# A graph network's two stages: folding, node update, row norm, store and U as a pipeline over groups of four blocks

## What was changed

The fold goes by groups of four blocks: one transpose for both halves of the first half of `acc`, one two-pass matmul for the second, one for `present`. ScalarE takes `sum_q`'s second part and `sum_e + 1e-6` from PSUM, VectorE makes the reciprocal and the sum, GpSimd the product, the difference and the weighting with `present`, VectorE the update and the centring, ScalarE the square and the root, VectorE the sums and the inverse, GpSimd the last product and the clearing of O; each group is stored when it is ready. For U, two blocks are transposed at once (128 rows), A lies on both halves of the partitions, each half of the turned tile goes through its own A into a bank of its own, and ScalarE copies the even blocks, VectorE the odd ones. `acc` moves to the end of `big`.

```diff
+        acc = big[:, ta:ta + 2 * AN].rearrange("p (q n) -> p q n", q=2)
-        A = sb("A", [D, H, D])
+        A = sb("A", [P, H, D])
+        fold_a, fold_b = (psA, psS1), (psS, psT)
+        u_turn, u_banks = (psX, psN), ((psV, psM), (psS1, psT))
+        def copy_U(copy, u, i):
+            n = len(range(4 * u + i, min(4 * u + 4, NB), 2))
+            ps = u_banks[u % 2][i]
+            for hp in range(2):
+                for h in range(2):
+                    src_ = ps[h * D:(h + 1) * D, hp * 2 * P:hp * 2 * P + n * P]
...
+                        last = copy(to[:, i, :, :, 2 * hp + h, :], src_.rearrange("f (j w n) -> f j w n", j=2, n=GN))
 # SyncE
-            sp.wait_ge(s_x1, 1)
-            sp.dma_start(x1_dram..., x1v[:, :, :]).then_inc(s_x1d, 16)
+            for g in range(UG):
+                b0, nb = wide_of(g)
+                sp.wait_ge(s_x1, g + 1)
+                sp.dma_start(x1_dram[b0 * P:(b0 + nb) * P, :]..., x1v[:, b0:b0 + nb, :]).then_inc(s_x1d, 16)
 # GpSimd
+            def towards(g):
...
+                pool.wait_ge(g_q, g + 1)
+                last = pool.memset(O[:, b0 * P:(b0 + nb) * P], 0.0)
...
+                pool.tensor_tensor(r, r, sum_q[g % 3][:, 0:n], ALU.mult).then_inc(g_prod, 1)
+                pool.wait_ge(g_prod, g + 1)
+                pool.tensor_tensor(r, r, x_, ALU.subtract).then_inc(g_diff, 1)
+                pool.wait_ge(g_diff, g + 1)
+                pool.tensor_tensor(r3, r3, present_w[...]..., ALU.mult).then_inc(g_ratio, 1)
+            def normalise(g):
+                pool.wait_ge(g_inv, g + 1)
+                pool.tensor_tensor(x_, x_, stat[...]..., ALU.mult).then_inc(s_x1, 1)
+            for g in range(UG + 4):
+                if 0 <= g - 4:
+                    normalise(g - 4)
+                if g < UG:
+                    towards(g)
+            pool.wait_ge(s_x1d, 16 * UG)
 # VectorE
+            def take_sums(g):
+                dve.wait_ge(g_e, g + 1)
+                dve.reciprocal(ratio[g % 3][:, 0:n], sum_e[g % 2][:, 0:n])
+                dve.tensor_tensor(sum_q[g % 3]..., fold_a[g % 2]..., sum_q[g % 3]..., ALU.add)
+                dve.tensor_scalar(present_w[...], fold_b[g % 2][:, GW:GW + nb], 0.5, 1.0 - BETA, ALU.is_gt, ALU.mult).then_inc(g_q, 1)
+            def centre_first(g):
+                dve.wait_ge(g_ratio, g + 1)
+                link(dve.scalar_tensor_tensor(out=x_, in0=x_, scalar=2.0, in1=ratio[...], op0=ALU.mult, op1=ALU.add))
+                link(dve.tensor_reduce(s_, xv_, AX_X, ALU.add))
+                link(dve.tensor_scalar(m_, s_, 1.0 / D, None, ALU.mult))
+                dve.tensor_tensor(xv_, xv_, m_..., ALU.subtract).then_inc(g_mid, 1)
+            def spread_first(g):
+                dve.wait_ge(g_sq, g + 1)
+                link(dve.tensor_reduce(s_, sq1[g % 2]..., AX_X, ALU.add))
+                dve.tensor_scalar(m_, s_, 1.0 / D, 1e-5, ALU.mult, ALU.add).then_inc(g_var, 1)
+            def invert_first(g):
+                dve.wait_ge(g_dev, g + 1)
+                dve.reciprocal(stat[...], stat[...]).then_inc(g_inv, 1)
+            for g in range(UG + 3):
...
+            for u in range(UG):
+                if wide_of(u)[1] > 1:
+                    dve.wait_ge(s_up, u + 1)
+                    copy_U(dve.tensor_copy, u, 1).then_inc(s_ud, 1)
 # ScalarE
+            keep_turned(0)
+            for u in range(UG):
+                if u + 1 < UG:
+                    keep_turned(u + 1)
+                act.wait_ge(s_up, u + 1)
+                copy_U(act.copy, u, 0).then_inc(s_uc, 1)
 # TensorE
+            for g in range(UG):
+                if g > 1:
+                    pe.wait_ge(g_q, g - 1)
+                for b in range(nb):
+                    pe.transpose(fold_a[g % 2][:, b * P:(b + 1) * P], acc[:, 0, n0:n0 + P], ident[:, :])
+                    pe.matmul(fold_b[g % 2][:, b * D:(b + 1) * D], acc[:, 1, n0:n0 + P], ident[:, D:D2], start=True, stop=True)
+                    last = pe.matmul(fold_b[g % 2][:, GW + b:GW + b + 1], present[:, n0:n0 + P], ones[:, :], start=True, stop=True)
+                last.then_inc(s_fold, 1)
+            def turn_nodes(u):
+                pe.wait_ge(s_x1, u + 1)
...
+            def through_A(u):
+                pe.wait_ge(s_xTc, u + 1)
+                if u > 1:
+                    pe.wait_ge(s_uc, u - 1)
+                    pe.wait_ge(s_ud, u - 1)
+                for hp in range(2):
+                    for i in range(min(2, nb)):
+                        r = slice(i * D, (i + 1) * D)
+                        last = pe.matmul(u_banks[u % 2][i][:, hp * 2 * P:hp * 2 * P + n], A[r, 2 * hp:2 * hp + 2, :]..., xt1[u % 2][r, 0:n], start=True, stop=True)
+                last.then_inc(s_up, 1)
+            turn_nodes(0)
+            for u in range(UG):
+                if u + 1 < UG:
+                    turn_nodes(u + 1)
+                through_A(u)
```

More of the change, by code:

```diff
@@ L61, in gnn_resnorm_kernel @@
     UG = -(-NB // 4)
+    assert NB % 4 == 1
     LAST = N - (NB - 1) * P
@@ L83, in gnn_resnorm_kernel @@
         AN = NPAD + 2 * W
-        acc = big[:, 0:2 * AN].rearrange("p (q n) -> p q n", q=2)
-        t0 = 2 * AN
+        ta = (NW + 1) * P - 2 * AN
+        acc = big[:, ta:ta + 2 * AN].rearrange("p (q n) -> p q n", q=2)
+        t0 = 0
         e_sb = [big[:, t0 + k * SC:t0 + (k + 1) * SC].rearrange("p (h c e) -> p h c e", h=2, c=CPP) for k in range(S1)]
@@ L91, in gnn_resnorm_kernel @@
         src_hi = big[0:TP_, t0 + RE:t0 + 2 * RE]
-        sums = big[:, t0:t0 + NB * EW]
-        t1 = t0 + max(S1 * SC, NB * EW)
+        t1 = t0 + S1 * SC
         dst_all = big[0:TP_, t1:t1 + RE]
@@ L97, in gnn_resnorm_kernel @@
         U = big[0:D, :]
-        assert t1 + 2 * RE <= (NW + 1) * P and 3 * RE <= S1 * SC
+        assert t1 + 2 * RE <= ta and 3 * RE <= S1 * SC and NB * D <= 2 * RE
         x1 = sb("x1", [P, NB * D])
@@ L113, in gnn_resnorm_kernel @@
         wo = sb("wo", [P, D])
-        A = sb("A", [D, H, D])
+        A = sb("A", [P, H, D])
+        present_w = sb("present_w", [P, NB])
+        eps = sb("eps", [P, 1])
         O = sb("O", [P, (NW + 1) * D])
@@ L136, in gnn_resnorm_kernel @@
         idx2 = [dst_bs[:, 3 * CH + k * S2 * CPP:3 * CH + (k + 1) * S2 * CPP] for k in range(SB)]
-        assert SB * S2 * CH <= t0 and SB * S2 * CPP <= CH
+        assert SB * S2 * CH <= ta and SB * S2 * CPP <= CH
         dst_perm = big[0:TP_, t1 + RE:t1 + 2 * RE]
@@ L175, in gnn_resnorm_kernel @@
         TB = 4
+        GW = 4 * D
         TG = -(-NB // TB)
         TW = TB * D
+        sum_e = [XS[:, k * GW:(k + 1) * GW] for k in range(2)]
+        ratio = [XS[:, (2 + k) * GW:(3 + k) * GW] for k in range(3)]
+        sum_q = [XS[:, (5 + k) * GW:(6 + k) * GW] for k in range(3)]
+        sq1 = [Pm[:, k * GW:(k + 1) * GW] for k in range(2)]
+        xt1 = [PT[:, k * GW:(k + 1) * GW] for k in range(2)]
         OT = [XS[:, k * 2 * CH:(k + 1) * 2 * CH] for k in range(2)]
@@ L195, in gnn_resnorm_kernel @@
         turn_banks = (psA, psS1, psV, psM)
-        fold_banks = (psA, psS, psS1, psT)
+        fold_a, fold_b = (psA, psS1), (psS, psT)
+        u_turn, u_banks = (psX, psN), ((psV, psM), (psS1, psT))
         s_dstt, s_dsts, s_x, s_w, s_dall, s_sall, s_vst, s_vld, s_codes, s_coded = (
@@ L213, in gnn_resnorm_kernel @@
         s_max, s_pass, s_passd, s_passp, s_moved = (sem(n) for n in ("passes_known", "pass_over", "pass_summed", "pass_counted", "span_moved"))
-        s_all1, s_fold, s_foldc, s_zero = (sem(n) for n in ("sums_complete", "folded", "fold_copied", "state_zeroed"))
+        s_all1, s_fold, s_zero = (sem(n) for n in ("sums_complete", "folded", "state_zeroed"))
+        g_e, g_q, g_ratio, g_prod, g_diff, g_mid, g_sq, g_var, g_dev, g_inv = (
+            sem(n) for n in ("group_e_kept", "group_q_kept", "group_ratio", "group_product", "group_difference", "group_centred",
+                             "group_squared", "group_variance", "group_deviation", "group_inverse"))
         s_wT, s_wTc, s_A, s_Ac = (sem(n) for n in ("wT", "wT_copied", "A_done", "A_copied"))
-        s_x1, s_x1d, s_xT, s_xTc, s_up, s_uc = (
-            sem(n) for n in ("x1_ready", "x1_stored", "xT_done", "xT_copied", "U_done", "U_copied"))
+        s_eps, s_x1, s_x1d, s_xT, s_xTc, s_up, s_uc, s_ud = (
+            sem(n) for n in ("eps_set", "x1_ready", "x1_stored", "xT_done", "xT_copied", "U_done", "U_copied", "U_copied_dve"))
         turn_steps = sem("turn_steps")
@@ L238, in xs, with four, wide_of @@
             return XS[:, (slot * CPP + c) * D:(slot * CPP + c + 1) * D]
+        def four(g):
+            return slice(4 * g, min(4 * g + 4, NB))
+        def wide_of(g):
+            return 4 * g, min(4, NB - 4 * g)
+        def copy_U(copy, u, i):
[4 more added lines that the diff above has]
+                    src_ = ps[h * D:(h + 1) * D, hp * 2 * P:hp * 2 * P + n * P]
+                    if n == 2:
```

(173 more changed lines are left out.)

## What the kernel has to compute

```python
# stage 1, edges -> nodes
zmax = max(x, axis=-1)
q = 0.95 * zmax[src] * e1 + e0                    # e0, e1: the two rows of an edge
sum_q, sum_e = segment_sum(q, dst), segment_sum(e1, dst)
new = 0.2 * x + 0.8 * sum_q / (sum_e + 1e-6)
new = where(degree > 0, new, x)
x1 = layernorm(x + new)                           # between the stages
# stage 2, attention over the edges
s = (x1[dst] @ Wq) . (x1[src] @ Wk) / 8           # per head; with A = Wq Wk^T / 8, U = x1 A
p = softmax of s over the edges of one dst
out = mean over heads of segment_sum(p * (x1[src] @ Wv), dst)
return layernorm(x1 + out @ Wout)
```

## Where the time went without the edit

| what | us |
|---|---|
| median of 3 runs (lowest to highest) | 2995.58 (2989.38 to 2998.26) |
| profiled execution: its time | 2992.95 |
| profiled execution: its span | 2991.2 |
| busy TensorE matmul / weight load | 2188.7 / 1580.3 |
| busy VectorE / ScalarE / GpSimd | 1762.0 / 1316.8 / 1863.8 |
| mean granted TensorE clock | 0.704 |

### Profiler output for the unedited kernel

The page is one execution under the profiler, slowest core; times in us unless marked ns, Lnnn a source line. Parts: engine busy times, 40 slices in busy tenths (PEclk is TensorE's granted clock), DMA queues, the critical chain, the costliest instruction groups (busy, mean ns, idle before and its releaser), DMA issues.

```text
span 2991.2 us, 78102 instructions
## 1 busy us (share of the span) xinstructions
PE 2188.7 (73%) x25208; PEld 1580.3 (53%) x25209; DVE 1762.0 (59%) x5859; ACT 1316.8 (44%) x3754; POOL 1863.8 (62%) x2579
## 2 busy tenths in 40 slices
PE   0476676667738686787788877878779877879875
PEld 0455565556713454555565554655546555556655
DVE  2676766666262565555555565555555565656568
ACT  0443433343116444544444454444445454545443
POOL 1355555554114767777777777777777777777750
PEclk9988887787556867667656677566675666766577
DMA  1455555553110222212222121222221222212111
GB/s 43 148 182 166 182 164 165 166 170 116 22 27 16 42 40 42 43 36 42 43 43 42 36 47 38 43 43 43 43 43 35 43 42 42 43 35 47 38 21 23
DMA packets 175515, 197.69 MB, mean 66 GB/s; under 512 B 94963, under 2 KB 97699, under 8 KB 173025
## 3 DMA queue, kind: packets, MB, share of 16 engines
q1 hardware_dynamic: 124838, 138.90, 16.3%
q0 software_dynamic: 50048, 51.35, 9.3%
HBM read 184.87 MB, written 5.25 MB: 64 GB/s over the span
## 4 chain that ended last, share of the span: by engine, by line
POOL 33%; PE 27%; issue 20%; DVE 9%; DMA 5%; SPq 2%; ACT 2%; DVEq 1%; ACTq 0%; POOLq 0%
POOL XS L456 32%; DMA XS<-x_dram,dst_bs 5%; PE psN L1135 3%; PE psS L1281 3%; PE psM L1240 3%; PE psV L1240 3%; PE psM L1135 2%; PE psX L1126 2%; PE psV L1126 2%; PE psT L1235 1%; POOL XS L405 1%; DVE O L728 1%; DVE zm L623 1%; PE psN L1230 1%; PE psX L1230 1%
## 5 line engine op out<-in xcount | busy, mean ns | idle before, releaser
L456 POOL DMA_INDIRECT XS<-x_dram,dst_bs x1564 | 1494.9, 956 | 585.6 <-issue 444.9
L725 DVE SCALAR_TENSOR_TENSOR l_st<-l_st,alpha,rsum 64x1 f32 x782 | 170.3, 218 | 534.3 <-PE psV L1240 281.3
L1281 PE MATMUL psS<-XT,Ubuf 96*128 96x512 f32 x522 | 418.0, 896 | 19.8 <-ACT Ubuf L987 19.3
L797 DVE TENSOR_REDUCE rmax<-psS 128x1 f32<-128x512 f32 x391 | 270.4, 692 | 114.1 <-PE psS L1281 81.5
L1240 PEld LDWEIGHTS psV<-XS,PT 128*128 128x128 f32 x1568 | 287.3, 273 | 1.5 <-ACT PT L1036 1.2
L1240 PE MATMUL psV<-XS,PT 128*128 128x64 f32 x1568 | 286.9, 348 | 0.7 <-ACT PT L1036 0.7
L1240 PEld LDWEIGHTS psM<-XS,dst_bs 128*128 128x128 f32 x1560 | 284.6, 272 | 1.6 <-ACT dst_bs L1036 1.6
L1240 PE MATMUL psM<-XS,dst_bs 128*128 128x64 f32 x1560 | 283.7, 346 | 0.7 <-ACT dst_bs L1036 0.7
L1036 ACT COPY dst_bs<-psT 128x512 f32<-128x512 f32 x195 | 114.3, 586 | 345.8 <-PE psT L1235 344.2
L1036 ACT COPY PT<-psT 128x512 f32<-128x512 f32 x196 | 114.9, 586 | 340.1 <-PE psT L1235 339.5
L1230 PEld LDWEIGHTS psX<-ident,XS 128*128 128x128 f32 x392 | 59.1, 185 | 385.8 <-issue 385.2
(11 more groups left out here) (267 smaller groups left out, 4386.2 us busy)
## 6 DMA issues: line engine op xcount, KB each, us to landing
big<-in_edge_attr_2x SPq DMA_DIRECT2D x195, 512.0 KB, 4.0
big<-dst_turned SPq DMA_DIRECT2D x49, 512.0 KB
XS<-x_dram,dst_bs POOLq DMA_INDIRECT x1564, 2.4
O<-codes_dram SPq DMA_DIRECT2D x200, 6.0 KB
x_dram<-x SPq DMA_DIRECT2D x1, 1568.0 KB, 8.8
out<-big SPq DMA_DIRECT2D x12, 128.0 KB
codes_dram<-O SPq DMA_DIRECT2D x3, 392.0 KB
dst_turned<-big SPq DMA_DIRECT2D x1, 784.0 KB
```

The source lines that it names most:

```text
L456: pool.indirect_dma_start(xs(k, j), None, x1_dram, bass.IndirectOffsetOnAxis(ap=idx2[b % SB][:, k * CPP + j:k * CPP + j + 1], axis=0)).the ...
L725: dve.scalar_tensor_tensor(out=ls, in0=ls, scalar=al[half], in1=rs[half], op0=ALU.mult, op1=ALU.add)
L797: dve.tensor_reduce(rmax[:, q:q + 1], psSc[q][:, :], AX_X, ALU.max)
L1281: pe.matmul(psSc[1 - a][:, :], Ubuf[1 - a][:, :], XT[(J - 1) % 3][:, :], start=True, stop=True).then_inc(s_done, 1)
```

## Forecast, written ahead of the run

Between the stages one engine works at a time; GpSimd's gathers bound the second stage. Earlier x1 and U start the 33rd gather near 865 instead of 953.7, 88 us less: 2907 us, from 2885 to 2932.

## Timing with the edit

Faster: a run takes 3.4% less time than it did.

| | before | after |
|---|---|---|
| median, us (lowest to highest, 4 runs each) | 2995.08 (2989.38 to 2998.26) | 2892.89 (2890.95 to 2897.76) |
| ratio, 95% interval | | 0.9663 (0.9644 to 0.9682) |
| span of the profiled execution, us | 2991.2 | 2891.3 |
| mean granted TensorE clock | 0.704 | 0.709 |
| fold starts / first gather / 33rd gather, us | 741.03 / 879.69 / 953.85 | 752.29 / 819.11 / 859.48 |

The kernel became 102.2 us faster. Busy time by stretch of the kernel after (length, then busy us and instructions of PE, PEld, DVE, ACT and POOL, granted clock, DMA share, GB/s): the fold of the first two groups, the groups, the groups' tail, U's first two groups on TensorE, the rest of U but for the copy of its last block, that copy and the loop's start.

The account below looks back on a forecast made before the run.

Parts of the forecast that it names:

- The gathers bound the loop and keep the shift: Second stage: bound by GpSimd's gathers, 0.95 us each and 0.30 of issue, so it keeps the 88 us.
- VectorE sets the pace of the groups, 4.5 to 5 us each, and x1 is ready 70 us after the fold starts: Between the stages: 13 groups, one fold ahead and the tail make about 70 us; x1 near 811 instead of 870.6.
- seven passes over a group's data at 0.3 us on VectorE: VectorE's share of a group: seven passes of some 0.3 us, besides a 1.6 us reciprocal and four small operations.
- The fold, forecast at 4.3 us a group: Fold on TensorE: 20 weight passes instead of 24 per group of four blocks, 0.214 us a pass, 4.3 us.
- The first gather follows x1 by 4 us, as the last store is small: Start of the gathers: the first some 4 us after x1; 32 gathers at 1.25 us end at 855.
- U takes 2.5 to 3.9 us a group at the low clock, and the first update comes at 854 to 872, after the 32 gathers: Making of U: starts near 811, ends between 843 and 861; first update 11 us later, at 854 to 872.
- Summed: the 33rd gather near 124 us after the fold's start (865), 88 us less: Sum of the terms: 33rd gather starts near 865 instead of 953.7, and the loop keeps that, 88 us less.
- The way to the other side, a lower clock in the loop after the rest is gone: Loop: without TensorE's 66 us rest, clock falls from 0.67 toward 0.62, TensorE limits, about 3010 us; chance of slower 0.03.

## Looking back

### Why the prediction was right

The main cause of the 102.2 us: the second stage is bound by GpSimd's gathers, of which 32 run ahead of the first update (which needs U), and the change lets the 33rd start 105.6 us earlier, counted from the start of the fold: at 107.2 us instead of 212.8. Of that, the pipeline alone gives 66.4 us (with U made as before, the 33rd gather came 146.4 us behind the fold's start instead of 212.8, and the kernel took 72.1 us less than before), and the new U alone 33.8 us (179.0 instead of 212.8, and the kernel took 32.2 us less).

- **The gathers bound the loop and keep the shift.** Right. It was argued from 0.95 us a gather, 0.30 of issue and little waiting. From the 33rd gather to the end it took 2037.4 us before, 2031.8 after, 2037.6 with the old U and 2037.0 with the new U alone; with the groups' arithmetic on VectorE alone it was 2048.4, for a reason that stays open.
- **VectorE sets the pace of the groups, 4.5 to 5 us each, and x1 is ready 70 us after the fold starts.** Right in kind, too long in size. The pace was 4.42 us and x1 was ready after 63.0 us (752.3 to 815.3): 4.9 to the first reciprocal, 47.5 to that of the twelfth group, 10.7 of tail. Some luck is in the size of the pace: the forecast counted seven passes over a group's data at 0.3 us on VectorE, besides the reciprocal, where the change gives it five, and they took 0.36 to 0.44 us each, so that two errors nearly cancel. The fold, forecast at 4.3 us a group, took 3.8 where it waited for nothing, less than VectorE's 4.42. When five passes of 0.42 us were given back to VectorE, the group took 6.48 us and the first gather came 23.1 us later. The Trainium skill's page "GPSIMD Engine Reference", section 4.1, calls GpSimd about twice as slow as VectorE for operations with two inputs. The trace agrees roughly: the four such operations of a group took 0.61 to 0.97 us on GpSimd and 0.42 to 0.43 on VectorE, 1.4 to 2.3 times as long. Since VectorE was the full engine, the slower one still took load from it at a gain.
- **The first gather follows x1 by 4 us, as the last store is small.** Right: 3.8 us (815.3 to 819.1), where the one store of before cost 9.1.
- **U takes 2.5 to 3.9 us a group at the low clock, and the first update comes at 854 to 872, after the 32 gathers.** This is the term that was mis-sized most, and what it had wrong is the clock. U took 25.2 us (814.6 to 839.8), 1.94 us a group on average, and the first update was through at 851.1, 8.4 us before the 33rd gather's turn at 859.5: it no longer holds anything. TensorE, VectorE and ScalarE in U, then U's last copy and the first update, from the timeline of the kernel after (start, length, engine, line):

```profile
814.65 0.79 PE L1323 MATMUL psV<-PT,A 64*128 64x256 f32 x1 [10.27 <-ACT PT L1060]
814.66 0.79 PE L1323 MATMUL psM<-PT,A 64*128 64x256 f32 x1
...
817.28 0.79 PE L1323 MATMUL psS<-PT,A 64*128 64x256 f32 x1
...
821.12 1.73 DVE L268 COPY big<-psM 64x256 f32<-64x256 f32 x4
821.16 1.50 ACT L268 COPY big<-psV 64x256 f32<-64x256 f32 x4
...
822.88 1.73 DVE L268 COPY big<-psT 64x256 f32<-64x256 f32 x4
822.96 1.50 ACT L268 COPY big<-psS 64x256 f32<-64x256 f32 x4
...
838.74 1.07 ACT L271 COPY big<-psV 64x128 f32<-64x128 f32 x4
...
850.56 0.58 DVE L806 SCALAR_TENSOR_TENSOR O<-O,alpha,psV 64x64 f32 x2
```

  At the low clock (0.51) TensorE needed 2.63 us for a group (the matmuls of the first start at 814.65, those of the second at 817.28), which lies in the forecast. But the clock rose: from 819.2 us on it was 1.00, TensorE was no longer the limit (it waited ten times for ScalarE's copy of the turned tile, 3.2 us in all), and the copies set the pace. Side by side on two engines they follow each other without a gap, 1.80 us a group on ScalarE, which also copies the turned tile, and 1.76 on VectorE. The two halves of A run at the same time, their records starting 0.01 us apart. The Trainium skill's page "TensorE: Matmul & The Clock Gate", Part 3, states that matmuls on different rows of the array overlap with starts some nanoseconds apart; the trace agrees.
- **Summed: the 33rd gather near 124 us after the fold's start (865), 88 us less.** It was 107.2 us, 16.8 earlier: 7.0 from x1 and 10 from U, which was forecast to hold the 33rd gather 10 us behind the 32 before it and held it by nothing, less 0.2 over store and gathers. In time it was 102.2 us less instead of 88.
- **The way to the other side, a lower clock in the loop after the rest is gone.** It did not come: the granted clock is 0.67 from 954 to 2891 us before and 0.67 from 859.5 to 2796 us after. That TensorE's rest between the stages keeps the loop's clock up was assumed from no row: with the new U alone, where TensorE still rests 66.8 us, it is 0.65 from 926.5 to 2863 us.

### What to carry to other kernels

Before a stage is pipelined, look for the engine that carries the end of the next stage, and count from when it can start and where it first stands still: here the gain was the 33rd gather's shift, not the work that the engines were spared. Where a stage feeds a consumer in two ways (data to fetch and a table that the first use needs), speed up both until each is just hidden behind the other; beyond that it pays nothing. In a pipeline over engines find the full one, and give passes from it even to an engine that is slower at them; here that was worth 23 us.

### What the runs showed of the hardware that was not expected

TensorE's clock rose in the new U and not in the old. In the new one of the whole change it stayed at 1.2 GHz (0.51) for the first 4.6 us, in which the engine worked for 4.55, and had 2.4 GHz (1.00) for the next 18.9. With the new U alone it was the same (length, then busy us and instructions of TensorE's matmuls and weight loads, VectorE, ScalarE and GpSimd, granted clock, DMA share, GB/s):

```profile
877.00:881.00 4.00, 3.77 (x16) 2.25 (x16) 0.55 (x2) 1.29 (x4) 0.00 (x0) 0.51 0.72 164
881.00:885.00 4.00, 3.71 (x29) 2.41 (x28) 3.84 (x10) 3.87 (x12) 0.00 (x0) 1.00 0.95 218
```

In the old U, put back into the pipeline, TensorE paused for ScalarE's copy in every group (30.70 us of work in 38.00) and stayed at 0.50 for all of it. Yet the fold of before, recorded as busy for 62.88 of 63.00 us, also stayed at 0.50:

```profile
741.00:804.00 63.00, 62.88 (x294) 62.79 (x294) 0.43 (x2) 7.78 (x17) 0.03 (x1) 0.50 0.00 1
```

Why the one rose and the other did not stays open; no run tried it.

VectorE's short operation on 128x4 elements took 449 ns while GpSimd was multiplying beside it and 172 ns with GpSimd's arithmetic taken out; the other one of its size took 238 and 172. Over twelve groups that is 4 us of VectorE's time. It goes along with GpSimd's work: in the group from 782.48 us, the first of the two ended at 785.83 and GpSimd's product at 785.80, the second at 786.90 and GpSimd's difference at 786.87. That GpSimd's access to memory causes it was not shown apart.
